# Per-row factors of a two-layer graph network: transposes on TensorE replaced by a round trip through DRAM, and VectorE's units moved two tiles later

**Profile.** How to read it: one execution, slowest core, us unless ns; L and a number is a source line. 1 busy time by engine, 2 the same in 40 slices (tenths; PEclk the granted TensorE clock), 3 DMA queues, 4 the chain that set the end, 5 groups by cost and what they waited for, 6 DMA issues and landing times.

```text
span 708.4 us, 14848 instructions
## 1 busy us (share of the span) xinstructions
PE 670.7 (95%) x4852; PEld 630.9 (89%) x4852; DVE 449.0 (63%) x1361; ACT 350.1 (49%) x827; POOL 386.3 (55%) x436
## 2 busy tenths in 40 slices
PE   4999999999999999999999999999999999999880
PEld 4889988999889998999889998999989998899870
DVE  6733677467566676476765775666764766654466
ACT  3663276263852468343762638524683437613422
POOL 4399288535783267732884347842677328823301
PEclk9899999999999999999999999999999999999995
DMA  8344414427171541726144271725517261405031
GB/s 288 108 133 159 153 61 147 151 76 252 50 246 53 161 175 59 238 74 220 61 143 153 74 247 49 235 65 155 180 60 237 74 222 59 145 34 178 1 120 59
DMA packets 64731, 94.87 MB, mean 134 GB/s; under 512 B 5440, under 2 KB 31680, under 8 KB 64704
## 3 DMA queue, kind: packets, MB, share of 16 engines
q1 hardware_dynamic: 64144, 94.13, 40.3%
q10 hardware_dynamic: 560, 0.39, 0.2%
HBM read 86.11 MB, written 8.39 MB: 133 GB/s over the span
## 4 chain that ended last, share of the span: by engine, by line
PE 82%; DVE 7%; DMA 3%; ACT 3%; issue 3%; POOL 0%; ACTq 0%; DVEq 0%; POOLq 0%; SPq 0%
PE hop L917 9%; PE hop L919 9%; PE hop L918 9%; PE hop L980 8%; PE hop L981 8%; PE hop L982 8%; PE gen L917 5%; PE gen L919 5%; PE gen L918 5%; DMA stage<-adj_dram 2%; DVE stage L749 2%; PE hop L1029 2%; PE misc L917 2%; PE misc L919 2%; PE misc L918 2%
## 5 line engine op out<-in xcount | busy, mean ns | idle before, releaser
L393 POOL TENSOR_TENSOR a_lo<-m_unit,a_hi 128x512 fp32r<-128x512 f32 x128 | 163.8, 1298 | 36.0 <-ACT a_hi L517 24.9
L917 PE MATMUL hop<-z_cat,a_hi 128*128 128x256 f32 x512 | 144.8, 283 | 0.0
L919 PE MATMUL hop<-z_cat,a_lo 128*128 128x256 f32 x512 | 144.1, 281 | 0.0
L918 PE MATMUL hop<-z_cat,a_hi 128*128 128x256 f32 x512 | 144.0, 281 | 0.0
L980 PE MATMUL hop<-y_cat,a_hi 128*128 128x258 f32 x480 | 136.5, 284 | 3.2 <-DVE stage L749 1.7
L981 PE MATMUL hop<-y_cat,a_hi 128*128 128x258 f32 x480 | 136.0, 283 | 0.0
L982 PE MATMUL hop<-y_cat,a_lo 128*128 128x258 f32 x480 | 134.3, 280 | 0.0
L455 POOL TENSOR_TENSOR xn<-xw,xn 128x256 f32<-128x256 f32 x64 | 47.3, 739 | 96.8 <-ACT xw L607 96.8
L918 PEld LDWEIGHTS hop<-z_cat,a_hi 128*128 128x128 f32 x512 | 96.4, 188 | 0.0
L917 PEld LDWEIGHTS hop<-z_cat,a_hi 128*128 128x128 f32 x512 | 96.4, 188 | 0.0
L919 PEld LDWEIGHTS hop<-z_cat,a_lo 128*128 128x128 f32 x512 | 96.4, 188 | 0.0
(11 more groups left out here) (174 smaller groups left out, 1502.5 us busy)
## 6 DMA issues: line engine op xcount, KB each, us to landing
m_unit<-adjT_dram SPq DMA_DIRECT2D x128, 256.0 KB, 5.2
stage<-adj_dram SPq DMA_DIRECT2D x128, 256.0 KB, 4.0
stage<-xT_dram SPq DMA_DIRECT2D x32, 256.0 KB, 5.3
xn<-x_dram SPq DMA_DIRECT2D x16, 512.0 KB, 4.6
out_dram<-v_sb SPq DMA_DIRECT2D x14, 512.0 KB, 3.3
out_dram<-v_sb SPq DMA_DIRECT2D x4, 256.0 KB, 2.1
xw<-Wk_dram SPq DMA_DIRECT2D x2, 256.0 KB, 7.0
xn<-bk_dram SPq DMA_DIRECT2D x1, 384.0 KB, 9.1
```

What stands on the lines that cost most here:

```text
L393: TT(a_lo[:, jt, cols], m_unit[:, u % MR, :], a_hi[:, jt, cols].bitcast(F32), ALU.subtract)\
L917: mm(o, l_hi, r_hi, start=first, stop=False)
L918: mm(o, l_hi, r_lo, start=False, stop=False)
L919: return mm(o, l_lo, r_hi, start=False, stop=last)
```

**Starting point.**

| | before |
|---|---|
| median of the timed runs | 707.9 us |
| profiled execution, its own time | 710.3 us |
| span of the profile | 708.4 us |
| mean granted TensorE clock | 0.983 |
| TensorE busy | 670.7 us, 95% |
| VectorE busy | 449.0 us, 63% |
| ScalarE busy | 350.1 us, 49% |
| GpSimd busy | 386.3 us, 55% |
| share of TensorE in the chain that ended last | 82% |
| TensorE idle ahead of the `si_b` transposes, released by VectorE | 2.6 us in 8 waits, longest 1.5 us |

**Computes.**

```python
Xw = X @ Wv + bv
sj = Xw @ aw[:d, 0]
si = Xw @ aw[d:, 0]
e = leaky_relu(sj[:, None, :] + si[:, :, None] + ab[0], negative_slope=0.2)
alpha = A * exp(e)                       # 1024 x 1024 for each graph
transition = alpha / (sum(alpha, axis=-1, keepdims=True) + 1e-12)
for k in range(3):                       # hop 0, 1, 2
    H = H + Xk @ Wk[k] + bk[k]
    Xk = transition @ Xk
x = layernorm(x + relu(H))
# second layer: q, k, v = x W; w = softmax over nodes of sum((q k^T) * adj); x = layernorm(x + w * v)
```

**Change tried.** With a front and a back in one slot, the transposes of `si_rows` are gone. SyncE stores column 2 of `factor`, one half of the nodes at a time, to a DRAM tensor (single elements of 4 bytes), loads each half back with the same row on all 128 partitions, and ScalarE copies the two rows into the PSUM banks, behind its work of hop-2 tiles 1 and 3. The loads of `m_unit` 5 to 11 are issued ahead of these transfers, with that of unit 4, and so are no longer behind the second half's output store and `xn` load. VectorE starts its units behind hop-2 tile 2 and does three of them behind tiles 5 and 6. Slot 0 keeps the transposes and the old schedule of units.

```diff
--- before.py
+++ after.py
@@ -112,6 +112,9 @@
         x1t_lo = z_cat[:, NT // 2:NT, :].rearrange("p a b -> p (a b)").rearrange("p (c n) -> p c n", c=DC)
 
 
+        si_row = sb("si_row", [P, NH, HALF])
+        si_dram = nc.dram_tensor("si_dram", (NH, HALF), F32, kind="Internal").ap()
+
         hop = [psum(f"hop{i}", [P, 512]) for i in range(2)]
         si_b = [psum(f"si_b{i}", [P, HALF]) for i in range(NH)]
         gen = [psum(f"gen{i}", [P, 512]) for i in range(3)]
@@ -144,7 +147,8 @@
 
 
         LO_AT_HOP2 = ((), (), (), (), (0, 1), (2,), (3,), (4,))
-        M_AT_HOP2 = ((0, 1), (2, 3), (4, 5), (6, 7), (8, 9), (10, 11), (12,), (13,))
+        M_AT_FIRST = ((0, 1), (2, 3), (4, 5), (6, 7), (8, 9), (10, 11), (12,), (13,))
+        M_AT_HOP2 = ((), (), (0, 1), (2, 3), (4, 5), (6, 7, 8), (9, 10, 11), (12, 13))
         XW_AT_FIRST = (0, 1, 2, 4, 6, 8, 9, 10)
         LO_LEFT = sum(len(us) for us in LO_AT_HOP2)
 
@@ -157,6 +161,8 @@
         s_xt = [sem(f"s_xt{i}") for i in range(XC)]
         s_adja = [sem(f"s_adja{i}") for i in range(UNITS)]
         s_adjs = [sem(f"s_adjs{i}") for i in range(SR)]
+        s_si_out = [sem(f"s_si_out{i}") for i in range(NH)]
+        s_si_in = [sem(f"s_si_in{i}") for i in range(NH)]
         s_xn = [sem(f"s_xn{i}") for i in range(NH)]
         s_out = [sem(f"s_out{i}") for i in range(NH)]
         s_last = sem("s_last")
@@ -307,6 +313,18 @@
                              adj[g].rearrange("(n p) j -> p n j", p=P)[:, it, h * HALF:(h + 1) * HALF])\
                     .then_inc(s_adjs[v % SR], 16)
 
+            def store_si(f, h):
+
+                sp.wait_ge(factor_done, nth(f, NT, (h + 1) * TPH))
+                sp.dma_start(si_dram[h].rearrange("(n p) -> p n", p=P), factor[:, h * TPH:(h + 1) * TPH, 2],
+                             allow_slow_non_contiguous=True)\
+                    .then_inc(s_si_out[h], 16)
+
+            def load_si(f, h):
+
+                sp.wait_ge(s_si_out[h], nth(f - 1, 16, 16))
+                sp.dma_start(si_row[:, h, :], si_dram[h:h + 1, :].to_broadcast([P, HALF])).then_inc(s_si_in[h], 16)
+
             def load_weights(group, sem_):
                 for dst, src in group:
                     sp.dma_start(dst, src.rearrange("(c p) n -> p c n", p=P)).then_inc(sem_, 16)
@@ -351,10 +369,14 @@
                         sp.dma_start(xn[:, tiles, :],
                                      x[g].rearrange("(n p) d -> p n d", p=P)[:, tiles, :]).then_inc(s_xn[h], 16)
                     if front and h == 0:
-                        load_adj_a(f, XC)
+                        for u in range(XC, MR):
+                            load_adj_a(f, u)
+                        if back:
+                            for i in range(NH):
+                                store_si(f, i)
+                            for i in range(NH):
+                                load_si(f, i)
                 if front:
-                    for u in range(XC + 1, MR):
-                        load_adj_a(f, u)
                     if not has_prior(f):
                         load_weights(((wqk_raw, WqkT), (wvT_raw, WvT)), s_par_rest)
                         sp.dma_start(bk_rows, bk.rearrange("(o k) d -> o (k d)", o=1).to_broadcast([P, K * D]))\
@@ -508,6 +530,15 @@
 
             def g_hi_columns(f):
                 nc.scalar.copy(y_cat[:, :, D:YL], factor[:, :, 1:2].to_broadcast([P, NT, 2])).then_inc(g_hi_done, 1)
+
+            def si_copy(f, h):
+
+                act.wait_ge(s_si_in[h], nth(f - 1, 16, 16))
+                if h == 0:
+                    act.wait_ge(m_done, nth(f - 1, UNITS, UNITS))
+                    if has_prior(f - 1):
+                        act.wait_ge(w_part_done, nth(f - 2, SU, SU))
+                nc.scalar.copy(si_b[h][:, :], si_row[:, h, :]).then_inc(si_done, 1)
 
             def a_hi_unit(f, g, back, u):
                 h, jt = divmod(u, NT)
@@ -608,6 +639,8 @@
                     if tail and it == 0:
                         normalise_out(t, NT - 1)
                     if front:
+                        if it in (1, 3):
+                            si_copy(f, it // 2)
                         for u in LO_AT_HOP2[it]:
                             a_hi_unit(f, g, back, u)
                     if it == 5:
@@ -855,7 +888,7 @@
                             dve.wait_ge(stats_done, nth(g, NT, TPH))
                             moments(g, 0, aggr_done, var_done)
                     if front:
-                        for u in M_AT_HOP2[it]:
+                        for u in (M_AT_HOP2 if back else M_AT_FIRST)[it]:
                             alpha_unit(f, u)
                 if front and not back:
                     alpha_unit(f, 14)
@@ -946,10 +979,6 @@
             def si_rows(f, h):
 
                 pe.wait_ge(y_lo_done, nth(f, NT, (h + 1) * TPH))
-                if h == 0 and has_prior(f):
-                    pe.wait_ge(m_done, nth(f - 1, UNITS, UNITS))
-                    if has_prior(f - 1):
-                        pe.wait_ge(w_part_done, nth(f - 2, SU, SU))
                 for n in range(TPH):
                     last = nc.tensor.transpose(si_b[h][:, n * P:(n + 1) * P],
                                                factor[:, h * TPH + n, 2:3].to_broadcast([P, P]), ident[:, :])
@@ -1118,7 +1147,7 @@
 
                 if front:
                     for nt in range(NT):
-                        if nt == NT - 2:
+                        if nt == NT - 2 and not back:
                             si_rows(f, 0)
                         xw2_tile(f, tail, nt)
                     if not back:
@@ -1129,8 +1158,6 @@
                             x1_transpose(g, front, 0)
                             x1_transpose(g, front, 1)
                         hop2_tile(g, it)
-                        if front and it == 0:
-                            si_rows(f, 1)
 
                 if front and not back:
                     for nt in range(NT):
```

**Predicted.** TensorE was taken to bound the kernel where the change acts. From 707.9 us, 8.7 us of transpose gaps come off and 1.5 us is given back: 700.7 us, between 698 and 709 us 8 times in 10.

**Effect.** The edit cost 3.8% of the run time.

| | before | after |
|---|---|---|
| median of the timed runs (four each) | 708.58 us | 736.5 us (735.23 to 737.46) |
| ratio to before, 95% interval | | 1.0379 [1.0358, 1.0401] |
| span of the profile | 708.4 us | 734.3 us |
| mean granted TensorE clock | 0.983 | 0.970 |
| TensorE waits in hop 2, released by VectorE's `xw` | none listed | 23.6 us in 7 |

The kernel became 3.8% slower, where a gain of 1.0% to 700.7 us had been forecast. The part that the forecast rests on did come: on TensorE's timeline of slot 4 the matmuls that stood around the transposes are now 0.12 us apart, from `xw2` tile 5 into tile 6.

A forecast was written before the change was run, and what follows sets the result against it.

The forecast's parts named there:

- TensorE as the bound: TensorE is busy 95% of the span; through xw2 and hop 2 its matmuls stand back to back.
- the gain: Removing 56 of 64 transposes in xw2 and hop 2 saves 1.25 us a slot, 8.7 us in seven slots.
- the landing of the first row: Factors ready near 319 us, then store and 5.2 us load: first row in PSUM near 328 us, little or no stall.
- The queue: Seven unit loads issued just ahead share the queue; in the slow case the store takes over 5 us behind them.
- Two more copies on ScalarE: Two added copies on ScalarE are off the path, as it idles most of hop 2.
- VectorE's fuller tiles: VectorE runs full through hop-2 tiles 4 to 6; x1T and q/k up to 1 us later, mostly within TensorE's slack.
- give-back of 1.5 us: 0.2 us a slot given back against the transposes' gain, 1.5 us in all.
- The slower side: Store over 5 us, VectorE some 4 us late, TensorE losing 2 us or more a slot: about 713 us; slower chance 0.15.

**Why the prediction was wrong.**

The main cause of the 3.8% loss is the store of 512 single 4-byte elements to DRAM, two of them a slot. They needed 10.5 us in the median to land, for 2 KB each, and at least 8 us of it are their own: in one slot the DMA engines were silent for 8 us while the store was still unconfirmed, and with the queue empty ahead of it a load that waited for the store left 8.1 to 10.8 us after the store's issue. With the stores taken out, and the loads reading another tensor, the kernel took 700.0 us instead of 736.5; with 2 KB stored in pieces of 16 bytes it took 701.0 us. The stores also hold up what is queued behind them: left in place, but with loads that read another tensor and wait for no store, the kernel still took 727.9 us.

- **TensorE as the bound, and the gain.** The forecast of the gain was 8.7 us, from the gaps that the transposes left between matmuls, 0.8 and 0.44 us a slot. It was right: `xw2` went from 6.67 to 5.86 us a slot in the changed kernel, hop 2 from 23.22 to 22.78 us in the kernel without the stores, and that kernel was 8.5 us faster than the kernel before.
- **The step that failed: the landing of the first row.** The forecast put it in PSUM near 328 us, from factors ready near 319 us, an unstated few microseconds for the store and 5.2 us for the load. That is 9 us for the whole route. In the changed kernel, in the same slot, ScalarE's copy started 343.68 - 325.36 = 18.3 us after the first store was issued, 12.8 of it the store and 5.4 the load, so the row came some 8 us after VectorE had asked for it. The load was sized well. The store had been given about 4 us (328 - 319 - 5.2) with no row behind it: the kernel before stores nothing but its output, in transfers of 256 and 512 KB, and never in single elements. The Trainium skill, "DMA: Bandwidth & Descriptors", section "Rules for kernel authors", says that a strided last dimension becomes one descriptor for each element. The trace agrees: there were 13056 packets under 512 B with the 14 stores and 5664 with the stores alone taken out, 528 for each store of 512 elements. The number of them is not the price, though: 512 pieces of 16 bytes landed in 6.4 us.
- **The queue.** The unit loads of 2 MB ahead of the transfers were named as a risk. Alone they are not the cause: with them in place the store in 16-byte pieces landed in 4.9 us and the kernel was faster than before. Issuing seven of them behind the transfers made it worse, 756.0 us: VectorE waited less for the row (20.6 us instead of 44.5), but the slow store then held back those loads and, behind them, a load of `xn` that TensorE's next stage needs. How much of the changed kernel's own loss the queue adds on top of the slow store no run separates.
- **Two more copies on ScalarE and VectorE's fuller tiles.** A give-back of 1.5 us had been forecast for them. The kernel before with the later units and the earlier loads alone took 708.9 against 708.5 us, and the kernel without the stores, which has the copies too, was 8.5 us faster than before, so there was room for it all. VectorE's units come in threes behind hop-2 tiles 5 and 6 only, not through tiles 4 to 6 as the forecast had it; nothing hung on that.
- **The slower side.** The mechanism named for it was the one that happened: a 4-byte store of over 5 us, VectorE late where it can't catch up, TensorE losing over 2 us a slot. It got a chance of 0.15 and a price of 713 us, against 736.5 measured. Its size missed because VectorE was 5 to 8 us late and not 4, and because hop 2 lost 32.3 us in seven slots: 23.6 us of waits and 8.7 us of more busy time for the same matmuls, a term that the forecast did not have. Of the 8.7 us, 7.7 lie in the last four of these slots, where the granted clock over hop 2 was 0.89 to 0.94 instead of 1.00; after the longest stall, 5.3 us, it was 0.50.

What stays open is why the 4-byte elements are slow. In the changed kernel the neighbours of each element in DRAM are also written by other partitions, 4 bytes apart, and no run separated the size of a piece from that.

**What to carry to other kernels.**

A transpose through DRAM can be cheaper than one on a saturated TensorE: here the route was worth 7.5 us of 708 with 128 pieces of 16 bytes and 7.1 us with 512 of them. Those two kernels show the time alone, since they load back values that are not those of `si`; no run has a store in such pieces that yields the right rows. Before a small strided store goes on a path, ask in what pieces it moves and measure that store itself; its bytes, and the landing times of large loads, say nothing of it. Look also at what stands behind it on the same queue, since the store can hold that back even where nothing waits for its data.

**What the runs showed of the hardware.**

- Stores of 512 elements of 4 bytes each, two in a row, from 128 partitions to DRAM, took 10.5 us in the median from issue to landing behind 2 MB of loads (8.8 to 12.8), and the first of the two 8.1 to 10.8 us with an idle queue. 512 pieces of 16 bytes took 6.4 us and 128 pieces of 16 bytes 4.9 us, both behind the same loads.
- The Trainium skill, "DMA: Bandwidth & Descriptors", section "Specifications", puts the line for full rate at 512 B and says that smaller transfers are read, modified and written back. Here pieces of 16 bytes lie far under that line as those of 4 do, and yet 512 of them landed in 6.4 us against 10.5; in this case a step of 4 us lies between 4 and 16 bytes, or in how the pieces lie in DRAM.
- Loads issued on the same queue behind such stores, which waited for none of them, reached their user 13.0 us after issue in one slot (328.37 to 341.40; 12.3 to 14.2 us over the seven), while the DMA engines moved 12 GB/s at a busy share of 0.63. In the changed kernel, with nothing behind the stores, the trace of the same slot shows no traffic at all for 8 us.
- TensorE idle for 5.3 us came back at a granted clock of 0.50 (1.2 GHz), and was at 0.81 in the fourth microsecond after it. A stall of 2.2 us in a later slot was followed by 0.50 too, between 1 and 2 us after TensorE had started again, while one of 2.8 us in an earlier slot was followed by 1.00.
